# Second graph layer of a four-layer model: weights scaled by key on ScalarE, key blocks added in pairs ahead of the sum products

### What is the reference?

```python
h = jnp.maximum(_layernorm(x, axis=-1), 0.0)
h = jnp.einsum('bni,oi->bno', h, W_proj).reshape(b, n, 4, 64)
src = jnp.einsum('bnhd,hd->bnh', h, attn_src)
dst = jnp.einsum('bnhd,hd->bnh', h, attn_dst)
logits = src[:, :, None, :] + dst[:, None, :, :]
logits = jnp.where(logits >= 0, logits, 0.2 * logits)
logits = jnp.where((adj > 0)[..., None], logits, -1e9)
attn = jax.nn.softmax(logits, axis=2)
x = x + jnp.einsum('bijh,bjhd->bihd', attn, h).reshape(b, n, 256)
```

### What was edited?

In layer 2 ScalarE writes `T * g` into PG (`gt`, two copies of 128x512 with a scale for each partition). VectorE makes `max(T * g, tcg1 * g) * mask` in place (`gw`), with `tcg1 * g` from one small product for each batch (`ggt`). V stays unscaled, so `gvals` is left to layer 1. When a chunk is ready, VectorE adds its two key blocks into Q (`ga`, 128x1024), and TensorE sums Q with ones once for each pair of heads (`gdn`) instead of PG once for each chunk (`gden`). ScalarE leaves out the copy of `g` for the sum products of layer 2. All engines get new orders: steps of layer 2 and their neighbours move, the iteration of ScalarE and that of TensorE are cut at another step, and adj is loaded one step of the queue earlier. Two of the four products `pj` of layer 1 and one transpose go from 32 columns of the array to 128, and one block `sq3` from 128 to 32. Some semaphores are merged. The core of it:

```diff
+    def gdn(self, b, pr):                                    # TensorE
+        if pr == 0:
+            self.take("O1", k.god[2].at(b, 0))
+        self.wait_ge(*k.gqa.at(b, 2 * pr + 1))
+        for t in range(NT):
+            for u in range(4):
+                m = e.matmul(k.O[1][32 * u:32 * u + 32, 0:128], k.ones_at(4 * pr + t), k.Q[:, u, 128 * t:128 * t + 128],
+                             start=(pr == 0 and t == 0), stop=(pr == 1 and t == NT - 1))
+        m.then_inc(k.gdn.sem, 1)
...
+    def gt(self, b, c, i):                                   # ScalarE
+        pr, jp = c // 2, c % 2
+        p, jt = k.PG[jp], 2 * jp + i
+        self.take(f"PG{jp}{i}", k.gpw.at(b, 2 * c + i))
+        self.take(f"PG{jp}{i} added", k.gqa.at(b, c))
+        if c < 2:
+            self.wait_ge(*k.gpv[1].at(b, 3 * c + 2))
+        self.wait_ge(*k.gtc[2].at(b, 0))
+        self.wait_ge(*k.lt[pr].nth(b, 1))
+        for h in range(2):
+            hh = 2 * pr + h
+            r = e.activation(p[:, 2 * i + h, :], s.T[hh], ACT.Copy, scale=s.tcg[:, 2, hh, jt:jt + 1])
+        r.then_inc(k.gsd.sem, 1)
...
+    def ggt(self, b):                                        # VectorE
+        self.wait_ge(*k.gtc[2].at(b, 0))
+        self.mark(e.tensor_tensor(s.tu[:, 1, :, :], s.tcg[:, 1, :, :], s.tcg[:, 2, :, :], ALU.mult), "ggt", 2, b)
...
+        if L == 2:                                           # VectorE, gw
+            if c == 0 and i == 0:
+                self.marked("ggt", 2, b)
+            self.wait_ge(*k.gsd.at(b, 2 * c + i))
+            for h in range(2):
+                u, hh = 2 * i + h, 2 * pr + h
+                e.scalar_tensor_tensor(out=p[:, u, :], in0=p[:, u, :], scalar=s.tu[:, 1, hh, jt:jt + 1],
+                                       in1=s.mT[:, jt, :], op0=ALU.max, op1=ALU.mult).then_inc(k.gm[2].sem, 1)
...
+    def ga(self, b, c):                                      # VectorE
+        pr, jp = c // 2, c % 2
+        p = k.PG[jp]
+        self.take(f"Q{jp}", k.gdn.at(b, pr))
+        self.wait_ge(*k.gm[2].at(b, 4 * c + 3))
+        e.tensor_tensor(k.Q[:, 2 * jp:2 * jp + 2, :], p[:, 0:2, :], p[:, 2:4, :], ALU.add).then_inc(k.gqa.sem, 1)
```

TensorE's order around layer 2, before and after (the steps between them are those of other batches):

```diff
         do.gpv(b5, 2, 0, 0)
+        do.rd3(b6)
         do.gpv(b5, 2, 0, 1)
-        do.den3(b6, 32)
-        do.gden(b5, 2, 0)
         do.gpv(b5, 2, 1, 0)
-        do.rd3(b6)
+        do.gpv(b5, 2, 1, 1)
         do.tt(b4, 1, 0)
         do.tt(b4, 1, 1)
-        do.gpv(b5, 2, 1, 1)
+        do.gdn(b5, 0)
         do.pj(b4, 1, 0, 32)
         do.pj(b4, 1, 1, 32)
-        do.pj(b4, 1, 2, 32)
-        do.pj(b4, 1, 3, 32)
-        do.gden(b5, 2, 1)
+        do.pj(b4, 1, 2)
+        do.pj(b4, 1, 3)
         do.gpv(b5, 2, 2, 0)
         do.gpv(b5, 2, 2, 1)
         do.grow(b4, 1, 32)
-        do.gden(b5, 2, 2)
         do.wo(b6, 0, 32)
         do.wo(b6, 1, 32)
+        do.gpv(b5, 2, 3, 0)
         do.qt(b3, 0)
-        do.gpv(b5, 2, 3, 0)
         do.gpv(b5, 2, 3, 1)
-        do.gden(b5, 2, 3)
+        do.gdn(b5, 1)
         do.qt(b3, 1)
```

More of the change, by code:

```diff
@@ L202, in __init__ @@
         self.w_first, self.w_kept = sem("s_wfirst"), sem("s_wkept")
-        self.w_small, self.w_norm, self.bvo_read = sem("s_wsmall"), sem("s_wnorm"), sem("s_bvoread")
+        self.w_small = sem("s_wsmall")
         self.consts, self.wx_ready = sem("s_consts"), sem("s_wx")
-        self.bvo, self.b_ready, self.bound = sem("s_bvo"), sem("s_bias"), sem("s_bound")
+        self.bias_row, self.bound = sem("s_bias_row"), sem("s_bound")
         self.chain_v, self.chain_p = sem("s_chain_dve"), sem("s_chain_pool")
@@ L320, in gadd, with gvals, ggt, gt @@
     def gadd(self, b, L): pass
-    def gvals(self, b, L): pass
+    def gvals(self, b): pass
+    def ggt(self, b): pass
+    def gt(self, b, c, i): pass
+    def ga(self, b, c): pass
+    def gdn(self, b, pr): pass
     def grow(self, b, L): pass
@@ L362, in prep_b @@
             self.wait_ge(k.w_kept, 16)
-            self.wait_ge(k.w_small, 16)
-            self.take("M0", (k.bvo_read, 1))
+            self.wait_ge(k.w_small, 32)
+            self.take("M0", (k.bias_row, 2))
             for kc in range(2):
@@ L510, in gpv, with gden @@
                              start=(jt == 0), stop=(jt == NT - 1))
-        m.then_inc(k.gpv[L].sem, 1)
+        m.then_inc((k.gpv[1] if L == 1 else k.gpw).sem, 1)
     @step
-    def gden(self, b, L, c):
+    def gden(self, b, c):
         e, k = self.e, self.k
         pr, jp = c // 2, c % 2
-        p = k.pairs(L, c)
+        p = k.pairs(1, c)
         if c == 0:
-            self.take("O1", k.god[L].at(b, 0))
-        self.wait_ge(*k.gm[L].at(b, 4 * c + 3))
+            self.take("O1", k.god[1].at(b, 0))
+        self.wait_ge(*k.gm[1].at(b, 4 * c + 3))
         for t in range(NT):
@@ L732, in gprep @@
         self.wait_ge(*k.gex[L].at(b, 0))
[L733 to L736, removed]
+        if L == 1:
+            if b >= 2:
+                self.wait_ge(*k.gpv[1].at(b - 2, 11))
+            e.activation(k.g_value(b).rearrange("p t h -> p h t"), s.ex[:, 2, :, :], ACT.Exp)
+        e.activation(s.tcg[:, :, :, :], s.ex[:, :, :, :], ACT.Exp).then_inc(k.gtc[L].sem, 1)
+    @step
+    def gt(self, b, c, i):
+        e, k, s = self.e, self.k, self.k.of(b)
+        pr, jp = c // 2, c % 2
[10 more added lines that the diff above has]
+        r.then_inc(k.gsd.sem, 1)
     @step
@@ L1032, in gvals @@
     @step
-    def gvals(self, b, L):
+    def gvals(self, b):
         e, k, s = self.e, self.k, self.k.of(b)
-        self.wait_ge(*k.gtc[L].at(b, 0))
-        self.wait_ge(*k.pjc[L].at(b, 3))
+        self.wait_ge(*k.gtc[1].at(b, 0))
+        self.wait_ge(*k.pjc[1].at(b, 3))
         v = s.V[:, :, :].rearrange("p t (h d) -> p t h d", d=64)
@@ L1082, in gw @@
         p, jt = k.pairs(L, c), 2 * jp + i
-        if L == 1 and c > 1:
-            self.wait_ge(*k.w2.at(b, 3))
-            self.take(f"PH{jp}{i}", k.gpv[L].at(b, 3 * c + 2))
-        else:
[L1087 to L1094, removed]
+        self.wait_ge(*k.lm[0].at(b))
+        if L == 2:
[6 more added lines that the diff above has]
+                                       in1=s.mT[:, jt, :], op0=ALU.max, op1=ALU.mult).then_inc(k.gm[2].sem, 1)
+        else:
+            if c > 1:
+                self.wait_ge(*k.w2.at(b, 3))
+                self.take(f"PH{jp}{i}", k.gpv[1].at(b, 3 * c + 2))
+            elif b:
+                self.wait_ge(*k.gpw.at(b - 1, 2 * (c + 2) + i))
+                self.wait_ge(*k.gqa.at(b - 1, c + 2))
+            self.wait_ge(*k.gtc[1].at(b, 0))
+            self.wait_ge(*k.lt[pr].nth(b, 0))
+            for h in range(2):
+                u, hh = 2 * i + h, 2 * pr + h
+                e.scalar_tensor_tensor(out=p[:, u, :], in0=s.T[hh], scalar=s.tcg[:, 1, hh, jt:jt + 1],
+                                       in1=s.mT[:, jt, :], op0=ALU.max, op1=ALU.mult).then_inc(k.gm[1].sem, 1)
+    @step
+    def ga(self, b, c):
+        e, k = self.e, self.k
+        pr, jp = c // 2, c % 2
[3 more added lines that the diff above has]
+        e.tensor_tensor(k.Q[:, 2 * jp:2 * jp + 2, :], p[:, 0:2, :], p[:, 2:4, :], ALU.add).then_inc(k.gqa.sem, 1)
     @step
@@ L1342, in tensor_program @@
         do.grow(b4, 1, 32)
-        do.gden(b5, 2, 2)
         do.wo(b6, 0, 32)
         do.wo(b6, 1, 32)
+        do.gpv(b5, 2, 3, 0)
         do.qt(b3, 0)
-        do.gpv(b5, 2, 3, 0)
         do.gpv(b5, 2, 3, 1)
-        do.gden(b5, 2, 3)
+        do.gdn(b5, 1)
         do.qt(b3, 1)
         do.sc0(b3, 0)
+        do.bd(b5, 2)
         do.b2r(b5, 2, 0)
-        do.bd(b5, 2)
         do.gpv(b4, 1, 0, 0)
+        do.b2r(b5, 2, 1)
+        do.sc0(b3, 1)
         do.gpv(b4, 1, 0, 1)
-        do.sc0(b3, 1)
-        do.b2r(b5, 2, 1)
-        do.gden(b4, 1, 0)
+        do.gden(b4, 0)
         do.gpv(b4, 1, 1, 0)
         do.gpv(b4, 1, 1, 1)
-        do.gden(b4, 1, 1)
+        do.sc0(b3, 2)
+        do.gden(b4, 1)
         do.gpv(b4, 1, 2, 0)
         do.gpv(b4, 1, 2, 1)
-        do.gden(b4, 1, 2)
+        do.gden(b4, 2)
         do.gpv(b4, 1, 3, 0)
         do.gpv(b4, 1, 3, 1)
-        do.sc0(b3, 2)
+        do.gden(b4, 3)
         do.tt(b5, 3, 0)
         do.tt(b5, 3, 1)
-        do.gden(b4, 1, 3)
         do.pv0(b3, 0)
-        do.bd(b4, 1, 32)
-        do.pv0(b3, 1)
+        do.bd(b4, 1)
         do.b2r(b4, 1, 0)
         do.b2r(b4, 1, 1)
+        do.pv0(b3, 1)
+        do.qk(b5, 0, 32)
         do.dn0(b3, 0)
-        do.qk(b5, 0, 32)
         do.sc0(b3, 3)
@@ L1433, in scalar_program @@
         b3, b4, b5, b6 = it - 3, it - 4, it - 5, it - 6
+        do.gt(b6, 3, 1)
+        do.qt(b4, 0)
+        do.gout(b6, 2, 1)
+        do.gsum(b6, 2)
+        do.qt(b4, 1)
+        do.ex0(b4, 0, 0)
+        do.ex0(b4, 0, 1)
+        do.ex0(b4, 1, 0)
+        do.ex0(b4, 1, 1)
+        do.gout(b5, 1, 0)
+        do.lnz(b6, 3, 0)
+        do.lnz(b6, 3, 1)
+        do.lnz(b6, 3, 2)
+        do.lnz(b6, 3, 3)
+        do.gout(b5, 1, 1)
+        do.tt(b6, 3, 0)
+        do.tt(b6, 3, 1)
+        do.gsum(b5, 1)
```

(144 more changed lines are left out.)

140 lines of the change are left out of this document (50 added, 90 removed).

### What does the profiler show before the change?

How to read it: one execution, slowest core, us unless ns; L and a number is a source line. 1 busy time by engine, 2 the same in 40 slices (tenths; PEclk the granted TensorE clock), 3 DMA queues, 4 the chain that set the end, 5 groups by cost and what they waited for, 6 DMA issues and landing times.

```text
span 3939.3 us, 116416 instructions
## 1 busy us (share of the span) xinstructions
PE 3836.2 (97%) x51684; PEld 1783.0 (45%) x51684; DVE 3198.1 (81%) x5923; ACT 2133.6 (54%) x3297; POOL 350.0 (9%) x464
## 2 busy tenths in 40 slices
PE   5799999999999999999999999999999999999997
PEld 2344444444444444444444444444444444444442
DVE  6688888888888888889888889888889888889854
ACT  3455555655555655555655565555555555555532
POOL 0001000000000000100000010000010000010000
PEclk9899999999999999999999999999999999999998
DMA  3112211112211112211122211112211112211111
GB/s 102 34 44 61 61 45 40 49 52 61 61 39 43 48 53 61 61 40 42 47 55 61 61 39 41 48 57 61 61 40 39 49 57 61 61 38 40 29 34 33
DMA packets 221749, 197.56 MB, mean 50 GB/s; under 512 B 145472, under 2 KB 180032, under 8 KB 220992
## 3 DMA queue, kind: packets, MB, share of 16 engines
q1 hardware_dynamic: 221248, 190.12, 17.5%
HBM read 138.95 MB, written 17.56 MB: 40 GB/s over the span
## 4 chain that ended last, share of the span: by engine, by line
PE 94%; DVE 3%; ACT 1%; DMA 1%; issue 0%; POOL 0%; SPq 0%; POOLq 0%; DVEq 0%; ACTq 0%
PE M L355 42%; PE O L509 11%; PE S L389 7%; PE S L566 6%; PE O L582 6%; PE O L524 6%; PE O L402 5%; PE M L450 3%; PE O L414 3%; PE M L437 2%; PE O L594 1%; PE M L377 1%; DVE PG L1093 0%; DVE Q L966 0%; ACT PP L669 0%
## 5 line engine op out<-in xcount | busy, mean ns | idle before, releaser
L355 PE MATMUL M<-hT,W 128*32 128x512 f32 x6144 | 707.5, 598 | 3.3 <-ACT hT L709 1.9
L669 ACT ACTIVATE PP<-S,reach 128x1024 f32<-128x1024 f32 x512 | 552.4, 1113 | 180.5 <-PE S L389 101.6
L957 DVE TENSOR_TENSOR PP<-PP,mT 128x1024 f32<-128x1024 f32 x512 | 603.0, 1214 | 25.9 <-ACT PP L669 25.6
L1093 DVE SCALAR_TENSOR_TENSOR PG<-g,tcg,mT 128x512 f32<-128x512 f32 x768 | 526.2, 740 | 44.3 <-DMA g<-t_rows 41.6
L355 PE MATMUL M<-W,H 128*32 128x256 f32 x8192 | 455.4, 379 | 0.0
L355 PEld LDWEIGHTS M<-hT,W 128*32 128x32 f32 x6144 | 189.6, 110 | 463.9 <-issue 375.5
L509 PE MATMUL O<-PG,V 128*32 128x512 f32 x3072 | 378.1, 598 | 2.8 <-DVE PG L1093 2.8
L789 ACT ACTIVATE PP<-S,sh 128x1024 f32<-128x1024 f32 x256 | 274.5, 1112 | 164.3 <-PE O L582 93.1
L355 PEld LDWEIGHTS M<-W,H 128*32 128x32 f32 x8192 | 263.4, 109 | 207.2 <-issue 36.6
L1204 POOL TENSOR_SCALAR ve<-mv 128x4 f32<-128x4 f32 x192 | 84.7, 441 | 3016.9 <-DVE mv L916 3016.9
L1124 DVE TENSOR_TENSOR PP<-PP,m 128x1024 f32<-128x1024 f32 x256 | 304.3, 1211 | 11.4 <-ACT PP L789 11.3
(11 more groups left out here) (130 smaller groups left out, 4971.0 us busy)
## 6 DMA issues: line engine op xcount, KB each, us to landing
g<-t_rows SPq DMA_DIRECT2D x128, 512.0 KB, 4.6
adj<-adj_in SPq DMA_DIRECT2D x32, 1024.0 KB, 5.7
x<-x_in SPq DMA_DIRECT2D x32, 512.0 KB, 4.1
z<-t_rows SPq DMA_DIRECT2D x64, 256.0 KB, 3.9
out<-x SPq DMA_DIRECT2D x32, 512.0 KB, 3.4
W<-w_in SPq DMA_DIRECT2D x1, 3200.0 KB, 12.5
mT<-z SPq DMA_TRANSPOSE x128, 2.5
m<-V SPq DMA_TRANSPOSE x128, 2.5
```

The lines of the kernel that those rows point to most:

```text
L355: m = self.e.matmul(out[c:c + tile], lhsT[:, c:c + tile], rhs, start=start, stop=stop)
L669: e.activation(p[:, 2 * pair:2 * pair + 2, :], k.S[:, 2 * pair:2 * pair + 2, :], ACT.Exp, bias=k.reach[:, 7:8], scale=SC0).then_inc(k.e0.s ...
L957: e.tensor_tensor(p[:, 2 * pair:2 * pair + 2, :], p[:, 2 * pair:2 * pair + 2, :], s.mT[:, jt:jt + 1, :].to_broadcast([128, 2, N]), ALU.mul ...
L1093: e.scalar_tensor_tensor(out=p[:, u, :], in0=s.T[hh], scalar=s.tcg[:, 1, hh, jt:jt + 1], in1=s.mT[:, jt, :], op0=ALU.max, op1=ALU.mult).th ...
```

### How long did it take before?

| | before |
|---|---|
| time, median of 2 runs | 3943.34 us (3942.74 to 3943.93) |
| profiled execution, its own time | 3941.09 us |
| its span | 3939.3 us |
| TensorE busy | 3836.2 us, 97% |
| VectorE busy | 3198.1 us, 81% |
| ScalarE busy | 2133.6 us, 54% |
| chain that ended last | TensorE 94%, VectorE 3%, ScalarE 1%, DMA 1% |
| mean granted clock of TensorE | 0.992 |

### What was expected?

TensorE was taken as the bound where the change acts. From 3943.3 us, 68.5 us of removed blocks came off and 5 us of new waits were added: 3879.8, rounded to 3879 us, range 3863 to 3906.

### Faster or slower?

Run time went up by 1.2%.

| | before | after |
|---|---|---|
| time, median of 2 runs | 3943.34 us | 3990.77 us (3988.93 to 3992.61) |
| ratio | | 1.012, 95% interval 1.0077 to 1.0164 |
| profiled span | 3939.3 us | 3990.8 us |
| TensorE busy | 3836.2 us, 97% | 3820.7 us, 96% |
| VectorE busy | 3198.1 us, 81% | 3303.0 us, 83% |

The account below looks back on a forecast made before the run.

Parts of the forecast that it names:

- The step that failed: Steady stretch, 1114 to 3800 us: TensorE is the bound, so two layer 2 blocks less per batch save 68.5 us.
- the new waits: Layer 2's path ScalarE, VectorE, TensorE through two reused buffers: 2 us added in the steady stretch, 3 us in the drain.
- A term that was mis-sized: Layer 2's sum products on TensorE: one block is 1.07 us; two blocks less, 32 times, save 68.5 us.
- A term that was put at nothing: Layer 1's projection: two of four products on whole columns instead of quarters, taken as even since the columns streamed stay.
- The costs of the added work: Layer 2: ScalarE's copies add 350 us, VectorE about 122 us net; neither engine passes TensorE.
- The way to a slower kernel: VectorE falls behind, laying one buffer's copies and addition bare: 3.96 us a batch, 127 us, about 4002 us; no separate chance.

### Why was the prediction wrong?

The prediction was 3879 us; the time was 3990.77 us, slower where it forecast faster.

**The step that failed.** The prediction said that TensorE is busy 2684.7 of 2686 us, so a microsecond taken from it comes off the time. The busy share was read rightly and the conclusion was wrong. In the kernel before, TensorE had no gap because its fixed order had just enough work in the places where another engine's answer is due (those that were looked at), so chains through the other engines had hardly any slack either. With two of layer 2's four blocks of sum products left out of the kernel before, and nothing else added, 57 us of TensorE's work went and the time fell by 7 us (ratio 0.9984, 0.9974 to 0.9993); with the other two left out, it fell by 7 us as well. That is the cause of the missing gain: the removed work stood over latencies. (For the last of the four blocks it is shown that it gave little, and not what it stood over.) The term that carried the mistake is that of the new waits, put at 2 us in the steady stretch and 3 us in the drain: from 1114 to 3800 us TensorE stands idle for 44.4 us in the changed kernel, where it was 1.3 us.

**Which latencies.** Between the projection of layer 1 and the output projection of layer 3, TensorE depends on a chain through ScalarE (its copy of the last product), VectorE (a copy and a maximum), GpSimd (the maximum over the partitions) and VectorE again (the exponents, then the product for the output projection). The chain of waits of the kernel after (start us, us, what):

```profile
1070.29 0.38 ACT V L742
...
1070.70 0.18 DVE stt L1091
...
1071.21 0.40 POOL amx L1269
...
1072.04 0.17 DVE ex L1114
...
1072.20 1.14 DVE hT L1213
...
1073.38 0.71 PE M L359 x9
```

From 1070.18, when TensorE goes on from the last projection product, to 1073.38, when the output projection begins, it is 3.20 us. Before, TensorE had 3.82 us of work there (1057.97 to 1061.79): a block, two steps of products with V, the row transpose and another block. After, the two blocks are gone from there, 1.8 us of products and the transpose remain, and TensorE waits for the exponential (0.53 us) and for VectorE's product (0.46 us) in every batch. The transpose of layer 3's reciprocals waits too, 0.34 us. And inside the projection the fourth product waits for a bank of PSUM: VectorE frees it with a copy that the new order puts behind 1.32 us of layer 2's products, so the fourth product begins 3.17 us after the first and not 2.68. TensorE's timeline shows the projection as one group without idle time, so this wait has to be read from the starts and from the chain of waits.

**Why it is even slower.** A typical iteration takes 119.93 us instead of 118.15. With 1.75 us of work taken out, 3.53 us were lost: 2.52 in the segment from the transpose of layer 3's sums to the output projection (14.08 us against 11.56 us for the same amount of work), 0.83 between there and layer 3's first query product, where TensorE waits 0.37 us for VectorE's normalization, and 0.18 elsewhere. Of the 2.52 us, 1.15 are behind the projection, 0.68 in it (about 0.5 of them the wait for VectorE's copy) and 0.44 ahead of the transpose of the reciprocals. The length of the added work isn't the cause: with ScalarE's copies and VectorE's additions cut to 4 of 512 columns, in the changed orders, the kernel took 3989 us. So the 47 us come with what that kernel keeps: the changed orders, the hand-offs of the new method and the places without those blocks. In reverse, two blocks added to the changed kernel, 56 us of TensorE's work, cost 22 us only.

**What stays open.** Which moved step or new hand-off costs the 47 us isn't settled. Repairs did not bring it back: the projection on quarters alone 3996 us, four moves for four waits 4012 us, the first block behind the projection 3999 us. The last one also took layer 2's product from between VectorE's copies, so that the four projection products took 3.60 us and not 4.25; but with the block gone from ahead of the projection TensorE waited there 0.73 us for ScalarE's copies, and 0.80 us behind the output projection for VectorE. That no single step carries the loss is consistent with that, but was not shown. Nor is it shown that the method must be slower: put into the orders of the kernel before it took 4118 us, but there VectorE stood 312 us waiting for copies that I had placed late on ScalarE.

**A term that was mis-sized.** A block was taken as 1.07 us, from the busy time of its group over the count. From start to start it takes 0.88 us; two blocks a batch are 57 us, not 68.5. (The sum of 3879.8 us rounds to 3880 and not to 3879, which changes nothing.)

**A term that was put at nothing.** The prediction took two of the four projection products on whole columns of the array as even. The four took 4.25 us from start to start against 3.57 us, but most of that is not the shape: with all four on quarters they took 4.08 us in the changed kernel, and the time was 3996 us. The shape costs 0.17 us; the wait for VectorE's copy costs the rest.

**What was right.** The costs of the added work: 337 us on ScalarE (350 forecast) and 155 us for the additions on VectorE (156), and that neither engine is busy for as much of the time as TensorE (63% and 83% beside 96%). The way to a slower kernel that the prediction named, one buffer's copies and addition laid bare in each batch for about 4002 us, lies near the measured time by luck: with the additions almost gone the kernel took 3994 us, and with the copies cut as well 3989 us. VectorE's fixed order does make TensorE wait, as that rival had it, but not by the load of those steps.

The Trainium skill, on its page "Perfetto Trace Analysis", section "Identifying the Most-Contended Engine", says that TensorE's matmul busy share is no good measure of how close a kernel is to its roofline, since the instructions are pipelined, and points to the busy share of the weight loads (and the share of peak arithmetic) instead. The traces agree so far as they can: the weight loads were busy for 45% of the span before, beside 97% for the matmuls, and the 97% did not tell that TensorE's work set the time. The same page of the Trainium skill, section "Optimization Strategy", says that once the engine is known one should look for the gaps on it and for what blocks it. Here the kernel before had next to no gap to find in its steady stretch (1.3 us of 2686); the chains showed only when work was taken away.

### What carries over to other kernels?

When an engine with a fixed order is busy without a gap, that says that its order is filled, and need not say that its work sets the time. Before counting on work to be removed, look at what stands behind it: find the answer of another engine that is due next, and compare its chain of latencies with the work that is left in front of it. Leaving the work out alone, with nothing put in its place, prices the gain before the replacement is written; and after such a change a tuned order is best looked at as a whole, since the three repairs tried here moved the wait and not the time.

### What did the runs show of the hardware that I had not expected?

A group of short overlapping products is overstated by its busy time: 16 sum products of 128 columns were 1.07 us by the group and 0.88 us from start to start, because the modelled end of one group lies over the beginning of the next. And a projection product, 264 columns wide, took a little longer on whole columns than on quarters: in the fourth place it was 1.08 us from its start to that of the next group (1069.10 to 1070.18), and 0.91 us with all four on quarters (2032.34 to 2033.25).
